# Token experts cut into full 128-column blocks, and three pieces of the step's order moved

## The chip, the cores and the metric

The kernel is one launch on the 8 cores of one Trainium2 chip. Each core holds 8 of the 64 images and runs the same program on them; no core waits for another. The metric is the device time of the slowest core in microseconds (us). Engines are called as in the profile: PE is TensorE (PEld its weight loads), DVE is VectorE, ACT is ScalarE, POOL is GpSimd, SP issues most transfers.

## The reference

An image of 224x224 is cut into 196 patches of 16x16. All sizes below are per image; D = 192, 12 heads of 16.

```
h = patches @ W                                        # tokens, 196 x 192
h = h + inner_model(layernorm(h))                      # a 16x16 model per head, one gradient step, then applied to q
h = h + token_experts(layernorm(h))                    # this change
h = h + causal_attention(layernorm(h))
h = h + soft_experts(layernorm(h))                     # 64 experts over 1024 slots

def token_experts(x):                                  # 4 experts, 192 -> 192 -> 192
    logits   = x @ router_w + router_b                 # 196 x 4
    dispatch = one_hot(argmax(softmax(logits)))        # one expert per token
    hid = gelu(x @ w1[e] + b1[e])                      # for all 4 experts e
    y   = hid @ w2[e] + b2[e]
    return sum_e(dispatch[:, e] * y[e]) + x
```

All four experts are computed for every token and the chosen one is picked by a multiplication with a 0/1 column. Everything is float32.

## The kernel before

The time has three parts: the token stages (embedding, inner model, token experts) up to about 217 us, then attention with the dispatch to the soft experts, then the soft experts. The change lies in the first part and in the passage to the second, where the token experts of the last two images are interleaved with the first attention work.

**Steps.** The token stages are a software pipeline over images. Step k handles three images: the front f = k (embedding, layernorm, first projections), the middle m = k - 1 (the inner model: gradient, new weights, their output), and the token experts n = k - 2. Each engine has its own written order (`body(f, m, n)`, once per engine) and works through it strictly in that order; engines meet by semaphores. A scheduler plays no part. Steps 1 to 4 also hold pieces of preparation for attention: on DVE `attention.prepare` between `normalise(f)` and `new_w1(m)`, on POOL in steps 2 and 3 a root. Steps 5 to 7 are free of these.

**The inner model's chain in a step.** DVE scales the kept activations (`x_hat`, L802), POOL and DVE alternate over the gradient's input (`gamma2_xh`, `less_target` L818, `g_xh`, `grad_in` L823 to L829, with `coefficient` L809 to L813 beside them), PE multiplies (`gradient`, L472), DVE makes new weights (`new_w1`, L835 to L842), PE applies them (`zbar`, L482), ACT squares, DVE sums (`zbar_variance`, L775), POOL takes a power (`zbar_root`, L332, 98x24), DVE scales (`normalise_zbar`, L853), PE turns and projects (`turn_zb`, `project_out`, L91, L495 to L501), DVE adds to h (L859) and takes the statistics for the token experts of the next step (`m_layernorm`).

**The token experts.** Features lie on 96 partitions in two chunks (DC = 2, DP = 96), with a 97th row of ones in the first chunk that carries the biases. PE turns the normalised tokens (`m_turn_x`, L91 into bank YB), ACT copies them to `m_xnT`, PE makes the logits (`router`, L516) and for each expert `hidden` (L527: 4 matmuls of 196 columns, weights 96 or 97 rows by 96 columns) into HB[0] or HB[1], ACT applies gelu (L696), PE makes `output` (L541: 4 matmuls of 192 columns, stationary 98 tokens wide) into YB, and DVE adds it through the 0/1 column (`add_expert`, L908). `choose` (L887 to L897) turns logits into the 0/1 columns by eight small DVE operations. YB holds turned tokens, logits and all four outputs by turns, so that each `output` waits for the `add_expert` before it.

A float32 matmul shows in the records as two passes, a turn (transpose) as one. So L527 of one expert is 8 records, and L541 too.

A matmul's rows and columns say which part of the 128x128 array it takes: up to 32, up to 64 or all rows, and the same for the stationary's columns. Before, the token stages use the whole array only; attention has 32-row pieces (L1466, three at a time, one after another in the program) and 32-column pieces (L1496), and the soft experts have 64-row halves (L2253), issued in turn for rows 0 to 63 and 64 to 127.

## Time and profile before

| | us |
|---|---|
| median of 3 runs | 764.68 (763.45 to 766.02) |
| the profiled execution | 763.0 |
| its span, slowest core (core 0) | 760.8 |
| spans of the 8 cores | 751.9 to 760.8 |
| mean granted clock of the cores | 0.942 to 0.958 |
| PE busy, core 0 | 690.4 (91%) |
| DVE busy | 454.1 (60%) |
| ACT busy | 311.9 (41%) |
| POOL busy | 172.9 (23%) |

PE is busy nine tenths of the time, but a share over the whole span says little about one stage: in the token stages some waits stand on PE in each step, and what one of them costs is read from the step. The granted clock is the share of 2.4 GHz that TensorE was given; it has two levels, 1.2 and 2.4 GHz. In the first 300 us of core 0 it falls to the lower one seven times for 3 to 17 us.

### The profile page before, as it was taken

What the parts mean: (1) busy time and instruction counts of PE and PEld (TensorE: products, weight loads), DVE (VectorE), ACT (ScalarE), POOL (GpSimd) and SP (SyncE); (2) the same over time, 40 slices, a digit from 0 to 9 for tenths busy, and PEclk for the clock granted to TensorE, in tenths of its full rate; (3) what the DMA queues carried; (4) which work ended last, traced back from release to release, by engine and by line L of the source; (5) the groups of instructions that cost most, each with busy time, mean ns of one, the idle gap of its engine ahead of it and who ended that gap; (6) DMA issues with size and microseconds to landing.
All of it is one profiled execution on the core that took longest, in us unless ns stands there. A gap on an engine that the chain in (4) does not pass through costs nothing.

```text
span 760.8 us, 13595 instructions; the slowest of 8 cores (751.9 to 760.8 us)
## 1 busy us (share of the span) xinstructions
PE 690.4 (91%) x5160; PEld 603.7 (79%) x5160; DVE 454.1 (60%) x1416; ACT 311.9 (41%) x854; POOL 172.9 (23%) x174
## 2 busy tenths in 40 slices
PE   4587999999988989999999999987889989999995
PEld 3456887888887767888878788776879989999995
DVE  5347567665776455888888888768553323423326
ACT  1132333343331633666666666575433323132211
POOL 2342653554342000111111111011100111001112
PEclk9867998999999877999999999999779999999999
DMA  8300000000000045000101010110675999999422
GB/s 196 69 1 11 12 1 12 12 1 1 0 2 0 1 144 179 2 32 12 43 1 44 1 43 2 43 42 1 183 233 142 273 277 310 299 291 300 102 63 64
DMA packets 44858, 65.50 MB, mean 86 GB/s; under 512 B 2641, under 2 KB 35191, under 8 KB 44504
## 3 DMA queue, kind: packets, MB, share of 16 engines
q1 hardware_dynamic: 35210, 58.19, 26.7%
q10 hardware_dynamic: 9584, 6.45, 4.2%
q8 instruction: 41, 0.67, 0.4%
q14 instruction: 23, 0.19, 0.1%
HBM read 50.84 MB, written 7.50 MB: 77 GB/s over the span
## 4 chain that ended last, share of the span: by engine, by line
PE 64%; DVE 19%; DMA 5%; POOL 4%; ACT 4%; issue 3%; SPq 0%; POOLq 0%; DVEq 0%; ACTq 0%
PE psum L2278 7%; PE psum L2247 5%; PE psum L2287 5%; PE psum L1553 5%; PE psum L440 5%; PE psum L1409 4%; PE psum L527 4%; PE psum L1599 4%; DMA expw_x<-slots 3%; PE psum L541 3%; PE psum L2253 3%; PE psum L1479 2%; PE psum L1466 2%; ACT ad_weights L1699 2%; PE psum L91 2%
## 5 line engine op out<-in xcount | busy, mean ns | idle before, releaser
L2356 ACT ACTIVATE exp_hid<-psum,expw_vectors 128x128 f32<-128x128 f32 x192 | 51.4, 399 | 111.2 <-PE psum L2253 111.2
L1699 ACT ACTIVATE ad_weights<-psum,ad_npk 98x98 f32<-98x98 f32 x192 | 56.2, 397 | 30.0 <-DVE ad_npk L1845 29.9
L1355 POOL TENSOR_TENSOR ad_s_rstd<-ad_s_veps,ad_mhalf 128x2 f32<-128x2 f32 x32 | 22.6, 707 | 178.9 <-DVE ad_s_veps L1939 178.9
L2211 POOL TENSOR_TENSOR exp_y_tile<-exp_y_tile,exp_b 128x768 f32<-128x768 f32 x14 | 23.2, 1680 | 153.7 <-DMA exp_y_tile<-exp_y 153.7
L527 PE MATMUL psum<-tm_m_xnT,tm_moe 97*96 97x196 f32 (+1 forms) x256 | 54.2, 365 | 0.0
L2396 DVE COPY exp_y<-psum 128x384 f32<-128x384 f32 x32 | 17.9, 558 | 60.6 <-PE psum L2278 60.6
L1553 PE MATMUL psum<-ad_d_xnT,ad_phi 96*128 96x196 f32 x256 | 52.5, 352 | 0.6 <-ACT ad_d_xnT L1726 0.6
L1599 PE MATMUL psum<-ad_d_xn,ad_d_weights 98*128 98x193 f32 x256 | 49.5, 336 | 1.6 <-ACT ad_slot_in L1746 1.6
L541 PE MATMUL psum<-tm_moe,tm_hidT 97*98 97x192 f32 (+1 forms) x256 | 47.5, 327 | 1.1 <-DVE tm_logits L882 1.1
L527 PEld LDWEIGHTS psum<-tm_m_xnT,tm_moe 97*96 97x96 f32 (+1 forms) x256 | 45.3, 182 | 2.7 <-issue 0.3
L332 POOL TENSOR_TENSOR tm_zrstd<-tm_zvar,tm_mhalf 98x24 f32<-98x24 f32 x8 | 33.3, 4162 | 60.3 <-DVE tm_zvar L777 60.3
L2287 PE MATMUL psum<-exp_y_tile,mix_weights 128*98 128x193 f32 x256 | 46.3, 330 | 0.7 <-DVE exp_acc L2413 0.7
L1599 PEld LDWEIGHTS psum<-ad_d_xn,ad_d_weights 98*128 98x128 f32 x256 | 42.2, 192 | 5.7 <-issue 4.4
L1553 PEld LDWEIGHTS psum<-ad_d_xnT,ad_phi 96*128 96x128 f32 x256 | 44.7, 201 | 2.1 <-ACT ad_d_xnT L1726 0.8
L2278 PE MATMUL psum<-expw_w,exp_hid 128*128 128x192 f32 x264 | 46.1, 328 | 0.0
L541 PEld LDWEIGHTS psum<-tm_moe,tm_hidT 97*98 97x98 f32 (+1 forms) x256 | 41.6, 166 | 4.7 <-issue 4.5
L440 PE MATMUL psum<-tm_w_in,tm_xnT 96*98 96x384 f32 (+3 forms) x128 | 43.1, 492 | 2.1 <-DVEq L976 2.1
L2278 PEld LDWEIGHTS psum<-expw_w,exp_hid 128*128 128x128 f32 x264 | 43.2, 190 | 0.5
L2287 PEld LDWEIGHTS psum<-exp_y_tile,mix_weights 128*98 128x98 f32 x256 | 41.0, 165 | 2.3 <-issue 1.0
L1842 DVE TENSOR_REDUCE ad_peak<-psum 98x9 f32<-98x882 f32 x32 | 34.4, 1074 | 8.3 <-PE psum L1470 8.3
L1409 PE MATMUL psum<-ad_w_in,ad_xnT 96*98 96x192 f32 (+3 forms) x128 | 38.1, 432 | 0.0
L1746 ACT ACTIVATE ad_slot_in<-psum,ad_s_shift,ad_s_rstd 128x192 f32<-128x192 f32 x64 | 29.7, 526 | 19.9 <-POOL ad_s_shift L1369 19.9
(247 smaller groups left out, 1482.4 us busy)
## 6 DMA issues: line engine op xcount, KB each, us to landing
expw_w<-in_soft_w SPq DMA_DIRECT2D x23, 1152.0 KB, 14.8
exp_w<-in_soft_w SPq DMA_DIRECT2D x9, 1152.0 KB, 13.1
expw_x<-slots SPq DMA_DIRECT2D x16, 384.0 KB, 12.9
exp_y_tile<-exp_y ACTq DMA_DIRECT2D x64, 96.0 KB, 7.9
slots<-ad_slot_in SPq DMA_DIRECT2D x7, 768.0 KB, 3.2
tm_xp<-in_patches SPq DMA_DIRECT2D x8, 196.0 KB, 2.6
out<-exp_acc SPq DMA_DIRECT2D x8, 147.0 KB
tm_moe<-in_moe SPq DMA_DIRECT2D x1, 1155.0 KB
```

Source lines behind the costliest of these rows:

```text
L440: mm = nc.tensor.matmul(o, xnT[f.b][0:K, c, t * TP:(t + 1) * TP], w_in[0:K, c, lo:hi], start=c == 0, stop=c == 1)
L527: mm = nc.tensor.matmul(HB[e % 2][0:DP, o * TOKENS:(o + 1) * TOKENS], w_1[0:K, c, e, o * DP:(o + 1) * DP], m_xnT[0:K, c], start=c == 0, st ...
L541: mm = nc.tensor.matmul(YB[0:TP, t * D:(t + 1) * D], hidT[e][0:K, c, t * TP:(t + 1) * TP], w_2[0:K, c, e], start=c == 0, stop=c == 1)
L1409: mm = nc.tensor.matmul(o, xnT[0:K, c, t * TP:(t + 1) * TP], w_in[0:K, c, lo:hi], start=c == 0, stop=c == 1)
L1553: mm = nc.tensor.matmul(ps[0:128, cols_bank(n, q), s * TOKENS:(s + 1) * TOKENS], phi[:, c, (2 * q + s) * 128:(2 * q + s + 1) * 128], d_xnT ...
L1599: mm = nc.tensor.matmul(ps[0:128, sums_bank(n, q), s * (D + 1):(s + 1) * (D + 1)], d_weights[q % 2][:, t, s * 128:(s + 1) * 128], d_xn[n % ...
L1699: ins = nc.scalar.activation(weights[:, j, columns], ps[0:TP, j, columns], ACT.Exp, bias=npk[:, h, t:t + 1])
L1842: nc.vector.tensor_reduce(peak[:, group, 2:2 + CAUSAL // TP], ps[0:TP, 0:GH, 0:CAUSAL].rearrange("p h (b k) -> p h b k", k=TP), AX_X, ALU. ...
L2247: nc.tensor.matmul(out_at(m, e), w_1[k % W1_BUFS][:, e, m * 128:(m + 1) * 128], xT_a[k % 2][:, e], start=m == 0, stop=False, skip_group_ch ...
L2278: mm = nc.tensor.matmul(ps[0:ROWS, bank, parity * D:(parity + 1) * D], hid[k % 2][:, m, e], w_2[k % W2_BUFS][:, e, m], start=m == 0, stop= ...
L2287: mm = nc.tensor.matmul(ps[0:TP, bank, t * (D + 1):(t + 1) * (D + 1)], mix_weights[:, n, tile, tokens], y_tile[tile % Y_BUFS][:, n], start ...
L2356: ins = nc.scalar.activation(hid[k % 2][:, m, e], ps[0:128, HIDS[e], m * ROWS:(m + 1) * ROWS], ACT.Gelu, bias=b_1[:, k * GE + e, m:m + 1])
```

## The change

**Blocks.** The four experts' 4 x 192 hidden features are laid out as six blocks of 128 columns: blocks 0, 2, 3, 5 (`WHOLE`) are the first 128 features of an expert, blocks 1 and 4 hold the last 64 features of two experts side by side. The input's 192 features are split 128 + 64 in place of 96 + 96; the last 64 stand twice, on partitions 0 to 63 and 64 to 127. So `hidden` is six matmuls over 128 rows (L542) and six over 64 rows (L536), the latter issued in pairs for the lower and the upper half of the rows, which write to different banks. `outputs` makes two experts at a time: four matmuls over 128 rows (L599) and four over 64 rows, again in pairs (L604), into YB and one of the HB banks.

**Biases.** The rows of ones go. The first bias is an operand of gelu, now six of 128x196 in place of four of 96x392. The router's bias is added when DVE reads the logits. The second bias becomes a small matmul of its own (`bias`, L585: 4 rows, the turned 0/1 columns times b2), for which PE turns the 0/1 columns (`turn_chosen`, L577) and ACT copies them, and one more DVE addition (`add_bias`).

**Order.** On PE all of `hidden` but its last third comes before `router` and `gradient`, the last third right behind `gradient`; `turn_chosen` stands ahead of `project_z`; `bias` and the first `outputs` stand ahead of `turn_zb`, the second `outputs` behind `project_out`; `project_kl` goes to the end of the step. On DVE `new_w1` moves ahead of `normalise(f)` and the preparation pieces, `read_logits` and `choose` behind them, `less_target` ahead of `coefficient`, `zbar_variance` ahead of `residuals`, and the last two `add_expert` stand behind `m_layernorm`. On ACT the squares and the copy of `z_out` are parted. The weights come in one transfer of 128 rows in place of two.

On PE, one full step from `gradient` to the next step's first matmul (tm_m_xnT are the turned tokens, tm_hidT the hidden features, tm_moe the experts' weights, tm_zb the inner model's output before it is turned). Before:

```order
L472 MATMUL psum<-tm_g,tm_k 97x96 x4
L541 MATMUL psum<-tm_moe,tm_hidT 98x192 x4
L91 MATMUL psum<-ident,tm_xn 96x98 x4
L527 MATMUL psum<-tm_m_xnT,tm_moe 96x196 x4
L482 MATMUL psum<-tm_w_1n,tm_qT 98x96 x4
L440 MATMUL psum<-tm_w_in,tm_xnT 98x384 x4
L541 MATMUL psum<-tm_moe,tm_hidT 98x192 x4
L527 MATMUL psum<-tm_m_xnT,tm_moe 96x196 x4
L541 MATMUL psum<-tm_moe,tm_hidT 98x192 x4
L440 MATMUL psum<-tm_w_in,tm_xnT 98x204 x4
L91 MATMUL psum<-ident,tm_zb 96x98 x4
```

And now, over the same stretch:

```order
L484 MATMUL psum<-tm_g,tm_k 97x96 x4
L536 MATMUL psum<-tm_m_xnT,tm_moe 128x196 x2
L542 MATMUL psum<-tm_m_xnT,tm_moe 128x196 x2
L494 MATMUL psum<-tm_w_1n,tm_qT 98x96 x4
L91 MATMUL psum<-ident,tm_xn 96x98 x4
L577 MATMUL psum<-ident,tm_chosen 4x98 x2
L452 MATMUL psum<-tm_w_in,tm_xnT 98x384 x4
L585 MATMUL psum<-tm_moe,tm_chosenT 98x192 x2
L599 MATMUL psum<-tm_moe,tm_hidT 98x192 x4
L604 MATMUL psum<-tm_moe,tm_hidT 98x192 x4
L91 MATMUL psum<-ident,tm_zb 96x98 x4
```

Between the new weights' product (L482, now L494) and the front's projection (98x384) the turn of the 0/1 columns (L577) is new, and the projection of 204 columns is gone from here.

On DVE, from the front's statistics to the sums over the inner model's output (tm_xn are the front's normalised tokens, tm_logits and tm_chosen belong to the choice of experts, tm_zvar to the inner model). Before:

```order
L882 COPY tm_logits<-psum 98x8
L82 TENSOR_SCALAR tm_xn<-h,tm_mv,tm_rstd 98x192 x2
L835 TENSOR_REDUCE tm_gsum<-psum 97x12
L842 TENSOR_TENSOR tm_w_1n<-tm_ttt_weights,tm_gc 97x192
L887 TENSOR_REDUCE tm_top<-tm_logits 98x2
L894 TENSOR_TENSOR tm_chosen<-tm_chosen,tm_left 98x2
L876 TENSOR_TENSOR tm_acc<-h,tm_m_xn 98x384
L908 SCALAR_TENSOR_TENSOR tm_acc<-psum,tm_chosen,tm_acc 98x192 x2
L775 TENSOR_REDUCE tm_zvar<-tm_zsq 98x24
```

And now:

```order
L907 TENSOR_REDUCE tm_gsum<-psum 97x12
L914 TENSOR_TENSOR tm_w_1n<-tm_ttt_weights,tm_gc 97x192
L82 TENSOR_SCALAR tm_xn<-h,tm_mv,tm_rstd 98x192 x2
L954 TENSOR_TENSOR tm_logits<-psum,tm_moe 98x8
L960 TENSOR_REDUCE tm_top<-tm_logits 98x2
L967 TENSOR_TENSOR tm_chosen<-tm_chosen,tm_left 98x2
L847 TENSOR_REDUCE tm_zvar<-tm_zsq 98x24
```

The new weights stand first, and the sums over the inner model's output no longer stand behind an addition of an expert.

The core of the diff:

```
-            transposes_pe(nc, m_xn, YB, ident, m_xnT_psum)
+            for t in range(TT):
+                a_at, b_at = (slice(c * TOKENS + t * TP, c * TOKENS + (t + 1) * TP) for c in range(2))
+                nc.tensor.transpose(YB[:, a_at], m_xn[:, t, 0:KA], ident[0:TP, 0:TP])
+                nc.tensor.transpose(YB[:, b_at], m_xn[:, t, D - 2 * KB:D], ident[0:TP, 0:TP])
+                mm = nc.tensor.transpose(YB[0:KB, b_at], m_xn[:, t, KA:D], ident[0:TP, 0:TP])
+            mm.then_inc(m_xnT_psum, 1)
+
+        def hidden_pairs(pairs):
+            for i in pairs:
+                for half in range(2):
+                    rows = slice(half * KB, (half + 1) * KB)
+                    nc.tensor.matmul(block_out(2 * i + half), w_1b[rows, i], m_xnT[rows, 1],
+                                     start=i % 2 == 0, stop=False, skip_group_check=True)
+
+        def hidden_blocks(blocks):
+            for b in blocks:
+                mm = nc.tensor.matmul(block_out(b), w_1a[:, b], m_xnT[:, 0], start=False, stop=True, skip_group_check=True)
+            mm.then_inc(hid_psum, 1)
+
+        def hidden(n):
+            pe.wait_ge(m_xnT_done, 2 * n.n + 1)
+            if n.n is not FIRST:
+                pe.wait_ge(y_used, n.n * Y_USES)
+            hidden_pairs((0, 1))
+            hidden_blocks((0, 2))
+            hidden_blocks((1, 3))
...
+        def last_hidden(n):
+            pe.wait_ge(gelu_done, n.n * BLOCKS + 4)
+            hidden_pairs((2,))
+            hidden_blocks((4,))
+            hidden_blocks((5,))
+
+        def turn_chosen(n):
+            pe.wait_ge(moe_steps, n.n * MOE_STEPS + CHOSEN_STEPS)
+            pe.wait_ge(logits_read, n.n + 1)
+            for t in range(TT):
+                mm = nc.tensor.transpose(YB[0:EXPERTS, t * TP:(t + 1) * TP], chosen[:, t], ident[0:TP, 0:TP])
+            mm.then_inc(logits_psum, 1)
+
+        def bias(n):
+            pe.wait_ge(m_xnT_done, 2 * n.n + 2)
+            pe.wait_ge(gelu_done, n.n * BLOCKS + 5)
+            for t in range(TT):
+                mm = nc.tensor.matmul(HB[0][0:TP, t * D:(t + 1) * D], chosenT[:, t * TP:(t + 1) * TP], moe_part["b_2"][0:EXPERTS],
+                                      start=t == 0, stop=True, skip_group_check=True)
+            mm.then_inc(y_psum, 1)
+
+        def outputs(n, pair):
+            if pair == 0:
+                pe.wait_ge(gelu_done, n.n * BLOCKS + 6)
+            else:
+                pe.wait_ge(y_used, n.n * Y_USES + 2)
+            shared = (1, 4)[pair]
+            places = ((YB, WHOLE[2 * pair]), (HB[1 - pair], WHOLE[2 * pair + 1]))
+            for out, b in places:
+                for t in range(TT):
+                    nc.tensor.matmul(out[0:TP, t * D:(t + 1) * D], hidT[:, b, t * TP:(t + 1) * TP], w_2[:, b],
+                                     start=t == 0, stop=False, skip_group_check=True)
+            for t in range(TT):
+                for half, (out, b) in enumerate(places):
+                    rows = slice(half * KB, (half + 1) * KB)
+                    mm = nc.tensor.matmul(out[0:TP, t * D:(t + 1) * D], hidT[rows, shared, t * TP:(t + 1) * TP], w_2[rows, shared],
+                                          start=False, stop=True, skip_group_check=True)
+            mm.then_inc(y_psum, 1)
...
 (DVE, body)
+            if m is not None: less_target(m)
             if m is not None: coefficient(m, late)
-            if m is not None: less_target(m)
             if m is not None: grad_in(m, late)
             if f is not None and f.n is not FIRST: layernorm(f, early)
-            if n is not None: read_logits(n)
+            if m is not None: new_w1(m, late)
             if f is not None and f.n is not FIRST: normalise(f)
             for piece in PIECES.get(step, ()):
                 attention.prepare(dve, piece)
-            if m is not None: new_w1(m, late)
+            if n is not None: read_logits(n)
             if n is not None: choose(n, moe)
...
```

## Rows read from the trace of the kernel before

**Rows 1.** Chain of waits, core 0, 142 to 193 us: start us, us, what.

```profile
142.70 0.53 DVE tm_xh L802 x2
...
167.45 0.53 DVE tm_xh L802 x2
...
175.03 1.52 PE psum L541 x8
...
178.92 2.59 PE psum L440 x8
181.51 1.31 PE psum L541 x8
182.82 1.34 PE psum L527 x8
...
185.46 1.39 PE psum L440 x8
...
188.49 1.31 PE psum L501 x8
...
192.18 0.53 DVE tm_xh L802 x2
```

**Rows 2.** Timeline, PE, step 6: start us, us, engine, line, what, records [idle before].

```profile
168.89 0.54 PE L91 MATMUL psum<-ident,tm_m_xn 98*96 98x98 f32 x4 [0.55 <-DVE tm_m_xn L82]
...
170.01 0.85 PE L516 MATMUL psum<-tm_moe,tm_m_xnT 97*98 97x4 f32 x8
...
170.72 2.89 PE L527 MATMUL psum<-tm_m_xnT,tm_moe 97*96 97x196 f32 x16
...
173.85 0.93 PE L472 MATMUL psum<-tm_g,tm_k 98*97 98x96 f32 x8 [0.24 <-DVE tm_g L829]
```

**Rows 3.** Timeline, DVE and POOL, step 6.

```profile
175.63 0.67 DVE L82 TENSOR_SCALAR tm_xn<-h,tm_mv,tm_rstd 98x192 f32<-98x192 f32 x2 [0.74 <-POOL tm_rstd L332]
176.22 0.35 DVE L835 TENSOR_REDUCE tm_gsum<-psum 97x12 f32<-97x192 f32 x1
...
177.38 0.36 DVE L842 TENSOR_TENSOR tm_w_1n<-tm_ttt_weights,tm_gc 97x192 f32<-97x192 f32 x1
177.66 0.15 DVE L887 TENSOR_REDUCE tm_top<-tm_logits 98x2 f32<-98x8 f32 x1
...
179.03 0.16 DVE L894 TENSOR_TENSOR tm_chosen<-tm_chosen,tm_left 98x2 f32<-98x2 f32 x1
...
181.27 4.16 POOL L332 TENSOR_TENSOR tm_zrstd<-tm_zvar,tm_mhalf 98x24 f32<-98x24 f32 x1 [5.67 <-DVE tm_zvar L777]
...
191.44 0.74 DVE L908 SCALAR_TENSOR_TENSOR h<-psum,tm_chosen,tm_acc 98x192 f32<-98x192 f32 x2
```

**Rows 4.** Timeline, PE, where 32- and 64-row pieces and turns stand.

```profile
255.94 1.50 PE L527 MATMUL psum<-tm_m_xnT,tm_moe 97*96 97x196 f32 x8
257.37 0.76 PE L1466 MATMUL psum<-ad_qkT 32*98 32x98 f32 x12
258.05 0.47 PE L1470 MATMUL psum<-ad_mask_qk,ad_ident_b 98*98 98x98 bf16 x6
...
570.01 1.61 PE L2253 MATMUL psum<-exp_xT_b,expw_w 64*128 64x128 f32 x24
571.55 4.17 PE L2278 MATMUL psum<-expw_w,exp_hid 128*128 128x192 f32 x24
575.56 0.60 PE L2225 MATMUL psum<-ident,expw_x 128*128 128x128 f32 x4
```

**Rows 5.** Timeline of step 2's preparation piece and of step 4's beginning.

```profile
65.55 3.06 DVE L1292 TENSOR_REDUCE ad_phi_sum<-ad_slot_in 96x8 f32<-96x512 f32 x3
...
114.30 0.61 DVE L802 TENSOR_TENSOR tm_xh<-tm_zt,tm_grstd 98x192 f32<-98x192 f32 x2
...
117.05 0.54 PE L91 MATMUL psum<-ident,tm_m_xn 98*96 98x98 f32 x4 [1.76 <-DVE tm_m_xn L82]
...
118.87 5.52 PE L527 MATMUL psum<-tm_m_xnT,tm_moe 97*96 97x196 f32 x16
```

More of the change, by code:

```diff
@@ L209, in token_stages @@
     left = sb("left", [TP, TT])
-    hidT = [sb(f"hidT{e}", [DP + 1, DC, TOKENS]) for e in range(EXPERTS)]
+    hidT = sb("hidT", [128, BLOCKS, TOKENS])
+    chosenT = sb("chosenT", [EXPERTS, TOKENS])
     acc = sb("acc", [TP, TT, D])
@@ L583, in _ @@
         att.fold_shift()
+        hidden(before)
         router(before)
-        hidden(before, 0)
         pe.wait_ge(acts_in_done, IMAGES)
         att.turn_x(0)
-        hidden(before, 1)
         gradient(last)
+        last_hidden(before)
         att.project_v(0)
-        output(before, 0)
         att.project_qk(0, 1)
-        hidden(before, 2)
         zbar(last)
+        turn_chosen(before)
         att.project_qk(0, 0)
-        output(before, 1)
-        hidden(before, 3)
-        output(before, 2)
+        bias(before)
+        outputs(before, 0)
         turn_zb(last)
@@ L601, in _ @@
         project_out(last)
-        output(before, 3)
+        outputs(before, 1)
         pe.wait_ge(zbT_done, IMAGES)
@@ L607, in _ @@
         m_turn_x(last)
+        hidden(last)
         router(last)
-        hidden(last, 0)
-        hidden(last, 1)
         att.turn_x(1)
         att.turn_scores(0, 0)
-        hidden(last, 2)
+        last_hidden(last)
         att.scores(0, 1)
-        hidden(last, 3)
-        output(last, 0)
+        turn_chosen(last)
         att.project_v(1)
         att.values(0, 0)
-        output(last, 1)
+        bias(last)
         att.turn_scores(0, 1)
-        output(last, 2)
+        outputs(last, 0)
         att.scores(0, 2)
@@ L624, in _ @@
         att.project_qk(1, 0)
-        output(last, 3)
+        outputs(last, 1)
         att.turn_scores(0, 2)
         att.scores(0, 3)
-        pe.wait_ge(y_used, EXPERTS * IMAGES)
+        pe.wait_ge(y_used, Y_USES * IMAGES)
         att.project_qk(1, 1)
@@ L763, in _ @@
     def _(dve):
-        for rows in (xnT[0], xnT[1], qT, m_xnT, *hidT):
+        for rows in (xnT[0], xnT[1], qT):
             nc.vector.memset(rows[DP:DP + 1], 1.0)
@@ L1000, in _ @@
         att.rotate_terms(0, 0)
-        add_expert(before, 1, moe)
+        add_bias(before, moe)
         normalise_zbar(last)
         att.rotate_sums(0)
-        add_expert(before, 2, moe)
+        add_expert(before, 0)
+        add_expert(before, 1)
         att.qkT_half(0)
```

202 lines of the change are left out of this document (117 added, 85 removed).

## The prediction, before the changed kernel had run

> **What bounds the kernel now.** I read the spans of the cores first, then the chain of waits over the token stages, then the timeline of one of its steps, and last the places where smaller pieces of TensorE's array are used. The change lives in the token stages and in the passage to attention; what follows keeps its work and can only start earlier or later.
>
> One step, from the scaling of the kept activations to the next, takes 192.18 - 167.45 = 24.73 us [rows 1]. It has two halves. In the first, DVE and POOL pass the inner model's gradient to and fro and PE waits a little: 0.55 us ahead of the turned tokens and 0.24 us ahead of the gradient [rows 2]. In the second, from 175.03 to 188.49 + 1.31 = 189.80 us, the chain lies on PE alone without a gap [rows 1]; the inner model's own path (sums, 4.16 us of POOL's power [rows 3], scaling) runs beside it and is ready just before PE turns its output. So PE's work counts fully behind the front's projection (L440, 178.92), and less ahead of it, where the DVE chain sets the time.
>
> **The change part by part: PE's work per image.** Prices: an output of one expert is eight passes in 1.31 us, 0.164 each; hidden eight in 1.34, 0.167 each [rows 1]; the router 170.72 - 170.01 = 0.71 [rows 2]. Before: hidden 32 passes 5.34, output 32 passes 5.24, router 0.71, four turns 0.34; together 11.6 us.
>
> After: hidden has 12 full passes (2.0) and 12 half-row passes. Whether two halves share the array is shown by L2253: 24 passes of 128 columns in 571.55 - 570.01 = 1.54 us, 0.064 each [rows 4]; a pass of 192 columns takes 0.164, so one of 128 alone would take some 0.11. Pairs run together, so the 12 cost as six: 1.0. Outputs have 16 full passes (2.62) and 16 half-row passes as eight (1.31). The second bias is four passes (0.66). Six turns in place of four cost 0.65, since four 128-column turns take (0.60 - 0.27 of tail, over three) 0.11 each [rows 4]. Router 0.7, turned choice 0.2. That is 9.1 us, 2.5 less.
>
> But each passage between whole array and smaller rows costs. L527's eight passes from 255.94 would end their stream at 257.28; the 32-row pieces start at 257.37, 0.09 later. L2278, behind the halves, takes 575.56 - 571.55 = 4.01 us for 24 passes that stream 24 x 0.1625 = 3.90, so its first pass is 0.1 longer [rows 4]. The price of one passage is thus near 0.2 us; its bounds are 0 (hidden under a wait of PE) and 0.3 (both ends slow). After has 12 an image: in and out of the pairs in hidden, last_hidden, both outputs, of the router's 64 rows, and of the bias's four rows. 12 x 0.2 = 2.4 us. So PE's work per image falls by only 0.1 us; the pairing pays for its own passages and no more.
>
> The Trainium skill has a rule that speaks against the change: in "TensorEngine Tiling (Array Packing)", section Tiling Modes, it says that changing the tiling mode drains the engine, while different tiles run in parallel, up to twofold for rows of 64 or less. The 0.09 us gap agrees with the drain and L2253 with the twofold. By the twofold alone the sum per image would be 2.5 us less, by both it is 0.1 less.
>
> **The change part by part: one step.** I work it in three stretches.
>
> Scaling to gradient: before 173.85 - 167.45 = 6.4 us. Now less_target no longer waits behind the coefficient, so the gradient's input would be ready some 0.4 us earlier. But PE comes later: project_kl (1.39) now stands behind the last outputs, and PE must do it, project_q (1.34), two embed halves (0.65 each), the turns (0.65), hidden (2.0 of eight full and four paired passes, plus two passages, 2.4) and router (0.7 plus two passages, 1.1) before the gradient: 8.2 us. Its start lies two additions of 0.74 [rows 3] and 0.1 before the scaling. 8.2 - 1.6 = 6.6: 0.2 later. The 0.55 us wait is gone, filled by project_kl.
>
> Gradient to the front's projection: before 178.92 - 173.85 = 5.07, all PE work. Now the turned choice stands ahead of the projection, and the choice comes behind the new weights and the front's tokens on DVE: gradient 0.93 [rows 2], new weights 177.74 - 176.22 = 1.52, tokens 0.59 (175.63 to 176.22), logits 0.2, choice 179.19 - 177.66 = 1.53 [rows 3], the turn itself 0.25, some 0.1 of semaphores: 5.1, against 4.9 on the same footing (the chain dates a pass by its end, 0.16 later). So 0.2 later. PE has only last_hidden (1.4), zbar (0.69) and four turns (0.34) to do behind the gradient, and so waits near 0.4 us for the new weights and 1.2 us for the choice. Queued behind that wait are the projection, then all the outputs; everything at the step's end waits for it.
>
> Projection to the next scaling: before 192.18 - 178.92 = 13.26. Now projection 2.59, bias 0.66 and two passages 0.4, outputs 1.97 and 0.36, turn 0.34 and 0.1, project_out 1.32 and 1.31, outputs 2.33, then two additions 1.48 and 0.1 of semaphores: 12.96, or 0.3 earlier. zrstd is off this path: its sums start earlier, since an addition of 0.74 no longer stands ahead. The extra add_bias on DVE (0.56, as the 98x384 forms) lies beside PE's outputs.
>
> Sum for a step: +0.1 us, so steps 5 to 7 give +0.3.
>
> **The special steps.** Step 1: the pieces (some 1.9 us) now stand behind the new weights, but PE then waits for POOL where project_kl used to be; bounds -1.9 and 0, taken -1.0. Step 2: the piece (3.06 us and a fourth part of 1.0 [rows 5]) delays the choice in place of the new weights; the projection follows the piece's end by 2.0 instead of 3.0 us, the piece starts 1.5 later, the gradient 1 to 2 earlier; bounds -2 and +1.3, taken -0.5. Step 3: a piece of 1.1, moved likewise, 0. Step 4 was 28.3 us long (142.70 - 114.30, less 0.1 since the chain dates a start that much later), because PE waited 1.76 us (POOL's root stood ahead of the tokens' root) and its clock then was at the lower level: 16 passes took 5.52 us [rows 5] instead of 2.89 [rows 2]. project_kl fills this wait now. 24.8 and 1.0 of its piece is 25.8: -2.5. The passage to attention: the last outputs are 1.0 longer and one addition (0.74) more stands behind them, against 0.74 earlier sums: +1.0. First loads and fewer row memsets lie beside the first transfers: 0, bounds -0.3 and +0.3. Sum -2.7 us.
>
> **The clock.** In place of the wait at a step's beginning stands one before the turned choice: 1.2 us in steps 5 to 7, 2.3 in steps 3 and 4. Before, 1.76 us of idle PE ahead of an almost empty router was followed by the lower level, 0.55 us was not. One such fall costs 5.52 - 2.89 = 2.6 us on hidden and 0.6 on the gradient, 3.2. I take one and a tenth of them for the slowest core: +3.5.
>
> Sum: -2.7 + 3.5 = +0.8 on the execution of 763.0 us (span 760.8 and 2.2 around it). That execution lies 1.7 under the median of the runs, so 763.0 + 0.8 + 1.7 = 765.5.
>
> **Rivals.**
> Faster, no fall of the clock: -2.7 alone, 762.0; and if the passages cost nothing, the six of a step that lie behind the projection (2 of bias, 4 of outputs) give back 1.2 us in six steps, 7 us: 755. For it: the 1.2 us wait is nearer to 0.55 than to 1.76 only by a little more than half. The Trainium skill's twofold (the section named above) without its drain would be this case. Against: the 0.09 us stands in the rows.
> Slower, the wait for the choice: if PE's idle time before the turned choice lets the clock fall in each of steps 3 to 7, five falls of 3.2 are 16 us, less 2.7: 764.7 + 13 = 778; two or three of them already give 768 to 772. The point from which it decides is the second fall on one core, since the slowest of eight sets the time. For it: two waits (0.4 and 1.2) stand within 3 us of each other, with short work between. Against: PE is dense before and behind.
> Slower, halves one after another: 0.33 to 0.67 more in each of four places, 2.0 us a step, 12 us: 777. Against it stands L2253.
>
> **How the numbers follow.** A difference under 0.3% (2.3 us) can't be told from none. No change (762.4 to 767.0): 0.38. Faster: 0.28, from the case without a fall together with step 1 or the passages at their lower bounds. Slower: 0.34, of which 0.31 is the clock and 0.03 the halves. The likeliest case's own range is 762 to 769. The range leaves out a tenth on either side: 756 (most of the passages hidden) to 774 (three to four falls).
>
> **What would show it.** Right: L536 and L604 in half of their passes' time; a gap of 0.09 and a first pass 0.1 longer at each passage; PE idle ahead of L577 by 1.2 us in steps 5 to 7 and by over 2 in steps 2 to 4, released by DVE's choice; steps of 24.8 us at full clock; a granted clock that falls behind L577's wait, not at a step's beginning. Wrong: steps of 23.5 us or less (passages or the wait overrated), or the chain running over POOL's power.

## The result

The changed kernel takes 773.82 us (median of 4 runs, 773.55 to 774.17), the kernel before, timed beside it, 764.07. The ratio is 1.0134 with a 95% interval of 1.011 to 1.0157: slower by 1.3%. In some executions the cores of one die show a lower clock and take longer; the times and ratios below leave these executions out, and where such an execution was traced, cores of the other die are read. The spans of the eight cores went from 751.9 to 760.8 us up to 764.0 to 771.9, their mean granted clocks from 0.942 to 0.958 down to 0.920 to 0.932. The forecast was no change, 765.5; the time lies at the upper end of the range (756 to 774), and the sign was missed.

Two words: a fall is a stretch in which the granted clock is at the lower level, and "the passage" below is the stretch of time to attention; the passages of an image, as in the prediction, are PE's changes between whole array and smaller rows.

The program has marks that both kernels share: the scalings of the kept activations (`tm_xh`), the first normalised tokens for the dispatch (`ad_d_xn`) and the first gelu of the soft experts. Cut at these marks, the medians over the eight cores are, in us:

| kernel | start | step 1 | 2 | 3 | 4 | 5 to 7, each | passage | attention | soft experts | median span |
|---|---|---|---|---|---|---|---|---|---|---|
| before | 30.3 | 25.1 | 29.0 | 26.6 | 27.3 | 24.73 | 83.0 | 266.2 | 193.2 | 757.0 |
| changed | 30.0 | 26.9 | 33.1 | 26.6 | 29.7 | 23.75 | 91.3 | 265.9 | 193.6 | 767.8 |

The medians are taken column by column, so a row does not add up to its span. The change gains 0.98 us in each step that has no preparation piece, and loses 1.9, 4.1 and 2.4 us in steps 1, 2 and 4 and 8.3 us in the passage, from the last scaling (218.4 on core 0) to the dispatch. The cores spread: before, the passage takes 79.4 to 89.1 us and step 4 25.7 to 28.3, by where falls come; in the changed kernel the passage takes 89.6 to 91.3. What lies behind the passage is as it was.

Rows of the view by windows, columns: window, its us, then busy us and count of PE, PEld, DVE, ACT, POOL, then the granted clock, DMA share and GB/s. First the kernel before, core 0, a steady step and the passage:

```profile
167.40:192.10 24.70, 23.66 (x149) 20.97 (x148) 15.98 (x57) 9.36 (x19) 11.87 (x8) 1.00 0.00 1
...
216.80:297.80 81.00, 72.51 (x511) 59.08 (x512) 45.75 (x144) 29.71 (x72) 10.14 (x10) 0.85 0.25 76
```

and the changed kernel, core 0:

```profile
170.90:194.60 23.70, 22.50 (x150) 18.24 (x149) 16.91 (x58) 9.51 (x22) 12.14 (x7) 1.00 0.00 1
...
218.40:309.70 91.30, 79.97 (x519) 61.34 (x520) 46.94 (x146) 31.54 (x81) 9.90 (x9) 0.76 0.22 68
```

In the steady step PE's work falls by 1.16 us (23.66 to 22.50) at a clock of 1.00 in both, and PE's idle time stays near 1.0 to 1.2 us. In the passage idle time grows by 2.8 us (81.0 - 72.51 = 8.5 to 91.3 - 79.97 = 11.3), but PE's busy time by 7.5, with the clock down from 0.85 to 0.76: most of the loss is work at the lower level.

**Step 6 of the changed kernel**, PE, core 0, timeline (start us, us, engine, line, what, records, [idle before and its releaser]); it answers [rows 1, 2]:

```profile
179.65 0.93 PE L494 MATMUL psum<-tm_w_1n,tm_qT 97*98 97x96 f32 x8 [0.23 <-DVE tm_w_1n L914]
...
181.89 0.33 PE L577 MATMUL psum<-ident,tm_chosen 98*4 98x98 f32 x2 [0.97 <-DVE tm_chosen L967]
182.06 2.75 PE L452 MATMUL psum<-tm_w_in,tm_xnT 97*98 97x384 f32 x8
184.74 0.89 PE L585 MATMUL psum<-tm_moe,tm_chosenT 4*98 4x192 f32 x4
185.56 1.54 PE L599 MATMUL psum<-tm_moe,tm_hidT 128*98 128x192 f32 x8
187.03 0.90 PE L604 MATMUL psum<-tm_moe,tm_hidT 64*98 64x192 f32 x8
187.85 0.54 PE L91 MATMUL psum<-ident,tm_zb 98*96 98x98 f32 x4
...
190.84 1.47 PE L599 MATMUL psum<-tm_moe,tm_hidT 128*98 128x192 f32 x8
192.24 0.90 PE L604 MATMUL psum<-tm_moe,tm_hidT 64*98 64x192 f32 x8
193.06 1.63 PE L452 MATMUL psum<-tm_w_in,tm_xnT 97*98 97x204 f32 x8
```

The waits are 0.23 us ahead of the new weights' product (L494) and 0.97 ahead of the turned choice (L577), both released by DVE. From L577 on there is no gap to the step's end. Each start minus the one before gives a price: the bias (L585) takes 185.56 - 184.74 = 0.82 where four passes of 0.164 stream 0.66, the second whole-array outputs (L599) 192.24 - 190.84 = 1.40 for 1.31, the pairs behind them (L604) 0.82 for 0.66. Where a passage lies at a piece's end it costs 0.09 to 0.16, and the eight half-row passes go as four.

**Step 2**, core 2 (in both kernels as long there as the median). The kernel before, by windows:

```profile
54.30:83.20 28.90, 25.93 (x145) 22.99 (x144) 20.02 (x62) 9.04 (x19) 14.16 (x8) 0.88 0.03 8
```

The changed kernel, by windows:

```profile
55.70:88.80 33.10, 27.10 (x148) 20.29 (x147) 21.36 (x64) 11.38 (x25) 15.68 (x9) 0.85 0.03 7
```

and its timeline there, DVE, PE and at the end the next scaling; L1374 answers to L1292 in [rows 5]:

```profile
65.40 3.02 DVE L1374 TENSOR_REDUCE ad_phi_sum<-ad_slot_in 96x8 f32<-96x512 f32 x3
...
68.35 1.05 DVE L1374 TENSOR_REDUCE ad_phi_sum<-ad_d_weights 96x8 f32<-96x512 f32 x1
...
71.32 0.49 PE L577 MATMUL psum<-ident,tm_chosen 98*4 98x98 f32 x2 [4.91 <-DVE tm_chosen L967]
...
71.60 5.33 PE L452 MATMUL psum<-tm_w_in,tm_xnT 97*98 97x384 f32 x8
...
76.86 1.59 PE L585 MATMUL psum<-tm_moe,tm_chosenT 4*98 4x192 f32 x4
...
78.38 2.88 PE L599 MATMUL psum<-tm_moe,tm_hidT 128*98 128x192 f32 x8
...
82.02 0.54 PE L91 MATMUL psum<-ident,tm_zb 98*96 98x98 f32 x4
...
88.78 0.62 DVE L874 TENSOR_TENSOR tm_xh<-tm_zt,tm_grstd 98x192 f32<-98x192 f32 x2
```

DVE does the piece (to 69.40), then the choice, and PE stands idle for 4.91 us. The projection starts 71.60 - 55.72 = 15.9 us behind the scaling. Before it was 69.89 - 54.27 = 15.6, but with a fall of the level at the step's start, which the changed kernel has not. Behind the wait the level falls: L452 takes 5.33 us where step 6 has 2.75, L585 1.59 for 0.89, L599 2.88 for 1.54, and from the projection to the next scaling it is 17.2 us, where it was 83.24 - 69.89 = 13.4 before and is 12.6 in step 6. In steps 3 and 4 PE waits 2.10 us ahead of the turned choice; the 1.76 us at step 4's start [rows 5] are gone, as project_kl now fills them.

**The passage**, core 0. The kernel before, PE:

```profile
248.08 1.05 PE L516 MATMUL psum<-tm_moe,tm_m_xnT 97*98 97x4 f32 x8 [0.57 <-ACT tm_m_xnT L691]
248.99 5.52 PE L527 MATMUL psum<-tm_m_xnT,tm_moe 97*96 97x196 f32 x16
254.30 0.86 PE L91 MATMUL psum<-ident,ad_xn 98*96 98x98 f32 x4
```

and DVE:

```profile
249.41 0.16 DVE L882 COPY tm_logits<-psum 98x8 f32<-98x8 f32 x1
...
251.54 0.67 DVE L82 TENSOR_SCALAR ad_xn<-h,ad_mv,ad_rstd 98x192 f32<-98x192 f32 x2
```

The changed kernel, PE:

```profile
251.97 1.68 PE L536 MATMUL psum<-tm_m_xnT,tm_moe 64*128 64x196 f32 x8 [0.57 <-ACT tm_m_xnT L751]
253.58 2.98 PE L542 MATMUL psum<-tm_m_xnT,tm_moe 128*128 128x196 f32 x8
256.36 0.71 PE L557 MATMUL psum<-tm_moe,tm_m_xnT 128*98 128x4 f32 x4
...
260.50 0.77 PE L91 MATMUL psum<-ident,ad_xn 98*96 98x98 f32 x4 [2.89 <-DVE ad_xn L82]
```

and DVE:

```profile
257.65 0.17 DVE L954 TENSOR_TENSOR tm_logits<-psum,tm_moe 98x8 f32<-98x8 f32 x1 [4.84 <-PE psum L560]
...
259.79 0.66 DVE L82 TENSOR_SCALAR ad_xn<-h,ad_mv,ad_rstd 98x192 f32<-98x192 f32 x2
```

Cut where the last image's expert work begins (L516 at 248.08 before, L536 at 251.97 now), the stretch from there to the dispatch is, before and changed:

```profile
248.08:297.79 49.71, 46.57 (x330) 36.77 (x333) 23.28 (x74) 22.28 (x58) 2.09 (x3) 0.76 0.40 124
...
251.97:309.66 57.69, 51.66 (x328) 39.03 (x331) 23.30 (x73) 23.01 (x61) 2.08 (x3) 0.66 0.34 107
```

It is 8.0 us longer, 5.1 of them busy and 2.9 idle. The other 2.4 us of core 0's passage lie ahead of it, in a fall that this core had not before; over the eight cores that first stretch is no longer than it was (33.6 us as the median, 34.6 before).

For the last image PE now does two thirds of `hidden` ahead of the router, at the lower level. The logits, read at 249.41 before, are read at 257.65. On DVE the normalisation of the next attention image (L82) is queued behind the choice, and PE waits 2.89 us for it, where it waited for nothing. The level then stays low from 260.7 to 277.7; before, it was back from 255.4 to 275.9.

### The profile page after: what moved, and what is told of

It is laid out like the page before. It is cut to its first block, busy times and chain, and to the rows that moved or that the text cites. A ratio compares the mean times of both kernels' runs of the same rounds, so it can differ in the third digit from the quotient of the medians.

```text
span 771.9 us, 13605 instructions; the slowest of 8 cores (764.0 to 771.9 us)
## 1 busy us (share of the span) xinstructions
PE 694.8 (90%) x5160; PEld 589.9 (76%) x5160; DVE 459.1 (59%) x1419; ACT 313.7 (41%) x878; POOL 174.4 (23%) x174
## 4 chain that ended last, share of the span: by engine, by line
PE 72%; DVE 16%; DMA 4%; ACT 4%; issue 2%; POOL 2%; SPq 0%; POOLq 0%; DVEq 0%; ACTq 0%
PE psum L2360 7%; PE psum L2369 6%; PE psum L2329 5%; PE psum L452 5%; PE psum L1635 5%; PE psum L1491 4%; PE psum L1681 4%; PE psum L599 3%; PE psum L2335 3%; DMA expw_x<-slots 3%; PE psum L1561 3%; PE psum L1548 2%; PE psum L542 2%; ACT ad_weights L1781 2%; PE psum L604 2%
## 5 line engine op out<-in xcount | busy, mean ns | idle before, releaser
L1781 ACT ACTIVATE ad_weights<-psum,ad_npk 98x98 f32<-98x98 f32 x192 | 56.1, 397 | 33.7 <-DVE ad_npk L1927 33.6
L452 PE MATMUL psum<-tm_w_in,tm_xnT 96*98 96x384 f32 (+3 forms) x128 | 45.8, 512 | 2.7 <-DVEq L1056 2.1
L344 POOL TENSOR_TENSOR tm_grstd<-tm_gvar,tm_mhalf 98x24 f32<-98x24 f32 x8 | 33.3, 4161 | 23.0 <-DVE tm_gvar L849 23.0
L1561 PE MATMUL psum<-ident,ad_weights 98*98 98x98 f32 x288 | 36.1, 264 | 2.3 <-ACT ad_weights L1781 0.9
L452 PEld LDWEIGHTS psum<-tm_w_in,tm_xnT 96*98 96x98 f32 (+1 forms) x128 | 24.0, 197 | 18.4 <-issue 14.6
L1828 ACT ACTIVATE ad_slot_in<-psum,ad_s_shift,ad_s_rstd 128x192 f32<-128x192 f32 x64 | 29.7, 525 | 19.9 <-POOL ad_s_shift L1451 19.9
L2329 PE MATMUL psum<-exp_xT_a,expw_w 128*128 128x128 f32 x288 | 36.9, 288 | 0.7 <-ACT exp_hid L2438 0.7
## 6 DMA issues: line engine op xcount, KB each, us to landing
exp_w<-in_soft_w SPq DMA_DIRECT2D x9, 1152.0 KB, 13.1
tm_moe<-in_moe SPq DMA_DIRECT2D x1, 1259.0 KB, 13.4
```

The source lines that it names most:

```text
L344: nc.gpsimd.tensor_tensor(out[:], x[:], mhalf[:, 0:x.shape[1]], ALU.pow).then_inc(done, 1)
L452: mm = nc.tensor.matmul(o, xnT[f.b][0:K, c, t * TP:(t + 1) * TP], w_in[0:K, c, lo:hi], start=c == 0, stop=c == 1)
L1561: mm = nc.tensor.transpose(ps[0:TP, j, columns], weights[:, j, columns], ident[0:TP, 0:TP])
L1781: ins = nc.scalar.activation(weights[:, j, columns], ps[0:TP, j, columns], ACT.Exp, bias=npk[:, h, t:t + 1])
L2329: nc.tensor.matmul(out_at(m, e), w_1[k % W1_BUFS][:, e, m * 128:(m + 1) * 128], xT_a[k % 2][:, e], start=m == 0, stop=False, skip_group_ch ...
```

## The experiments

The theory after the result, W: the loss is made by the order alone, in three places where a wait of PE is new, and mostly by the fall of the level behind each wait: the choice behind the pieces (steps 2 to 4), the router behind `hidden` for the last image, and in step 1 the hole that project_kl left. The rival, L: the half-row pairs leave the array too empty for the upper level, wherever the waits are.

### Each place by itself, and all three

In PE's order for the last image:

```
         m_turn_x(last)
+        pe.wait_ge(m_xnT_done, 2 * last.n + 1)
+        router(last)
         hidden(last)
-        router(last)
```

> The changed kernel, but for the last image alone, in the passage to attention, PE does the router ahead of the hidden blocks, as the kernel before did. Theory W (the order makes new waits of PE, and the clock falls behind them): the logits then come some 4 us earlier, the wait of 2.89 us ahead of the turn of the second attention image goes, and most of the 17 us at the lower clock level behind it with it. The passage (from the last scaling of kept activations to the first image's dispatch), 91.3 us as the median of the cores, falls to 82 to 88, the time from 773.8 to 765 to 771. Rival L (the half-row pairs and small pieces themselves leave the array too empty, so the level falls whatever the waits are): the 2.89 us goes but the lower level stays, 771 to 774.

Measured: 763.86 us, ratio to the kernel before 1.001 (0.9994 to 1.0027); the changed kernel had 1.0134. The passage falls from 91.3 to 81.4. Both are a little less than W expected. In its trace (core 3) the attention tokens are turned without a wait, and the turn takes 0.50 us, at the upper level:

```profile
250.55 0.82 PE L557 MATMUL psum<-tm_moe,tm_m_xnT 128*98 128x4 f32 x4 [0.57 <-ACT tm_m_xnT L752]
...
256.06 0.50 PE L91 MATMUL psum<-ident,ad_xn 98*96 98x98 f32 x4
```

On DVE, in all steps with a piece:

```
-            for piece in PIECES.get(step, ()):
-                attention.prepare(dve, piece)
             if n is not None: read_logits(n)
             if n is not None: choose(n, moe)
             if m is not None: zbar_variance(m, late)
             if n is not None: residuals(n, moe)
+            for piece in PIECES.get(step, ()):
+                attention.prepare(dve, piece)
```

> The changed kernel, but in steps 1 to 4 DVE does the pieces of preparation behind the choice, the sums over the inner model's output and the residual sum, not ahead of the choice. Theory W: PE's wait ahead of the turned choice falls from 4.9 (step 2) and 2.1 us (steps 3 and 4) to about 1 us, and the level falls no more behind it; steps 2 to 4, 89.4 us together, take 76 to 81, and the time is 761 to 767. Rival L: the waits shrink, but the lower level comes all the same, steps 2 to 4 take 84 or more and the time is 768 to 772.

Measured: 757.11 us, ratio 0.9933 (0.991 to 0.9956). Steps 2 to 4 take 25.1, 23.8 and 23.8, 72.6 together; this and the time are less than W expected. Step 2 by windows (core 0):

```profile
56.80:81.90 25.10, 22.61 (x149) 18.20 (x148) 21.05 (x63) 11.58 (x26) 15.60 (x9) 1.00 0.03 9
```

and its two longest waits of PE, by the timeline:

```profile
68.29 0.33 PE L577 MATMUL psum<-ident,tm_chosen 98*4 98x98 f32 x2 [0.80 <-DVE tm_chosen L967]
...
75.17 0.54 PE L91 MATMUL psum<-ident,tm_zb 98*96 98x98 f32 x4 [0.84 <-DVE tm_zb L925]
```

The clock is 1.00 throughout, with the pairs as they were. Against this step the changed kernel's step 2 can be parted: scaling to projection 15.9 us instead of 68.46 - 56.8 = 11.7, which is the wait, 4.2; projection to scaling 17.2 instead of 81.9 - 68.46 = 13.4, which is the fall, 3.8. The passage of this run parts the same two prices, since it keeps the changed kernel's order there: from L536 to the dispatch four cores (1, 4, 5, 7) take 52.2 us at a clock of 0.77, with 7.5 us idle, and three (0, 2, 6) 58.1 to 59.0 at 0.63 to 0.64, with 6.0 idle. The fall is worth some 6 us; with the router first the same stretch took 47.0 to 50.2 us.

On PE, in step 1:

```
+            if n is None and f is not None: project_kl(f)
             if m is not None: turn_zb(m)
             if m is not None: project_out(m)
             if n is not None: outputs(n, 1)
-            if f is not None: project_kl(f)
+            if n is not None and f is not None: project_kl(f)
```

> The changed kernel, but where a step has no token experts (step 1) project_kl stands ahead of the turned output, as before. Theory W: the 1.9 us of PE's wait ahead of that turn in step 1 is filled, step 1 falls from 26.9 to 25.0 to 25.8 us and the time to 771.5 to 773. Rival L: nothing but a shift, 773 to 775.

Measured: 773.73 us, ratio 1.0134 (1.011 to 1.0158), as the changed kernel. Step 1 falls to 24.2, more than expected, but step 2 rises from 33.1 to 34.5: PE now waits 1.87 us for the tokens at its start. The edit moves the wait to the next step. By the medians step 3 is also 1.7 us shorter (24.9), yet the time stays; why, these runs do not settle. W's expectation for the time was missed.

> The three edits together. Theory W: steps 1 to 4 take 101 to 107 us instead of 116.3, the passage 82 to 88 instead of 91.3, the time 752 to 760, faster than the kernel before (764.1), since steps 5 to 7 are each 0.98 us shorter than before. Rival L: 766 or more.

Measured: 750.26 us, ratio 0.9829 (0.981 to 0.9848): faster than the kernel before by 1.7%, with the same blocks, pairs and passages. Steps 1 to 4 take 24.2, 26.6, 23.8 and 23.8, the passage 83.7. The passage is as W expected, the steps and the time lower, and L is refuted as a cause by itself. What the third edit adds to the other two is not shown: against the second experiment step 1 is 2.5 us shorter and step 2 1.5 longer, and no run has the first two alone.

### Where the 0.98 us of a steady step come from

The blocks of the changed kernel in the order of the kernel before (PE: router, `hidden`, gradient, the front's turn, last third of `hidden`, ..., project_kl, turned output; DVE: pieces, new weights, choice; the turned choice behind project_z):

```
-            if n is not None: turn_chosen(n)
             if f is not None: project_z(f)
+            if n is not None: turn_chosen(n)
             if n is not None: bias(n)
             if n is not None: outputs(n, 0)
+            if f is not None: project_kl(f)
             if m is not None: turn_zb(m)
 ...
-            if f is not None: project_kl(f)
```

> The blocks, pairs and biases of the changed kernel, but in the steps the order of the kernel before on PE, DVE and ACT as far as the new pieces allow: router ahead of hidden, the front's turn ahead of the last hidden, project_kl ahead of the turned output, on DVE new weights behind the pieces and the choice behind the new weights; the turned choice stands behind project_z. In the passage the router of the last image is first. Theory W (the waits came from the order, the blocks gain): steps 2 to 4 as before (82.9 us together, not 89.4), passage 81 to 84, steps 5 to 7 at 24.2 to 24.7, since the blocks save 2.5 us of passes, pay some 1.6 for twelve passages and 0.5 to 0.8 for PE's wait for the copy of the turned choice; time 758 to 764. Rival L (the blocks' pairs bring the lower level): steps 2 to 4 at 87 or more, time 768 or more.

Measured: 780.16 us, ratio 1.0224 (1.0201 to 1.0247), slower than both. Steps 2 to 4 take 91.4 us together. These are L's numbers, and W's were wrong. The trace (core 4) shows waits that neither had. By windows, over 28 us, a little more than a step:

```profile
150.00:178.00 28.00, 24.75 (x152) 19.71 (x151) 17.03 (x58) 9.86 (x24) 11.90 (x7) 0.94 0.03 9
```

and the four waits of PE in a later step, by the timeline:

```profile
176.53 0.30 PE L522 MATMUL psum<-ident,tm_m_xn 98*128 98x98 f32 x1 [0.86 <-DVE tm_m_xn L82]
...
181.47 0.93 PE L484 MATMUL psum<-tm_g,tm_k 98*97 98x96 f32 x8 [0.41 <-DVE tm_g L903]
183.99 0.54 PE L91 MATMUL psum<-ident,tm_xn 98*96 98x98 f32 x4 [1.58 <-DVE tm_xn L82]
...
191.39 0.89 PE L585 MATMUL psum<-tm_moe,tm_chosenT 4*98 4x192 f32 x4 [0.40 <-ACT tm_chosenT L765]
```

In the kernel before an expert's output (L541) stands between the gradient and the front's turn; here nothing does, PE reaches the turn 1.58 us before DVE has the tokens, and it waits 0.86, 0.41 and 0.40 elsewhere. In steps 5 to 7 the level falls in 22 of the 24 steps of the eight cores, and they take 27.7 us as the median; the two without one (step 5 of cores 5 and 7) have the same four waits and take 26.1, still more than the 24.73 before. What the blocks save in passes turns into waits, and behind these the level is mostly low; the same pairs at full level in the runs above say that it is not the pairs alone. Of the orders tried, the blocks pay only in those that fill PE. The opposite case, the blocks of the kernel before in the new order, was not run, so what the order would give by itself is open; before the run only the copy of the turned choice had been counted as a wait.

From here on the edits are made to the kernel with the three edits (750.26 us). `project_kl` ahead of the turned output in all steps:

```
             if n is not None: outputs(n, 0)
-            if n is None and f is not None: project_kl(f)
+            if f is not None: project_kl(f)
             if m is not None: turn_zb(m)
 ...
-            if n is not None and f is not None: project_kl(f)
```

> As the three edits together (750.3 us), with project_kl ahead of the turned output in all steps, as the kernel before had it. Theory W: 1.4 to 1.6 us more of PE's work stand between the projection and the step's end, and PE waits 0.5 to 0.9 us at the start of the next step where project_kl covered it: steps 3 to 7 rise from 23.76 to 24.9 to 25.4, time 756 to 762. Rival (the same work in another place): 750 to 752.

Measured: 757.07 us, ratio 0.9917 (0.9899 to 0.9935), as W expected. Steps 3 to 7 take 24.94 us, 1.18 more, at the upper level. The wait that project_kl covered is back at the step's start, beside the old ones (core 0):

```profile
116.73 0.33 PE L577 MATMUL psum<-ident,tm_chosen 98*4 98x98 f32 x2 [0.96 <-DVE tm_chosen L968]
...
132.41 0.30 PE L522 MATMUL psum<-ident,tm_m_xn 98*128 98x98 f32 x1 [0.85 <-DVE tm_m_xn L82]
```

So in this order the place of project_kl is worth 1.18 us a step, more than the 0.98 that the whole change gains there.

The choice ahead of the new weights:

```
+            if n is not None: read_logits(n)
+            if n is not None: choose(n, moe)
             if m is not None: new_w1(m, late)
             if f is not None and f.n is not FIRST: normalise(f)
-            if n is not None: read_logits(n)
-            if n is not None: choose(n, moe)
```

> As the three edits together (750.3 us), but DVE reads the logits and chooses ahead of the new weights. Theory W: the wait ahead of the turned choice goes, but the new weights come 1.7 us later, PE waits some 2 us in one piece ahead of their product, and the sums for POOL's power come 1 us later; steps 3 to 7 rise from 23.76 to 24.3 to 24.8, with falls of the level in some of them: 754 to 764. Rival (only the sum of the waits counts, 1.2 us before and about 2 now): 24.5 us a step without falls, 753 to 755.

Measured: 757.01 us, a single execution, so no ratio is given. On cores 0 to 3 of its trace steps 3 to 7 are 24.6 us long without a fall and 26.3 to 29.5 with one. PE of core 0, by the timeline:

```profile
144.48 0.93 PE L494 MATMUL psum<-tm_w_1n,tm_qT 97*98 97x96 f32 x8 [1.57 <-DVE tm_w_1n L916]
...
146.36 4.52 PE L452 MATMUL psum<-tm_w_in,tm_xnT 97*98 97x384 f32 x8 [0.44 <-ACT tm_xnT L712]
...
170.80 1.60 PE L494 MATMUL psum<-tm_w_1n,tm_qT 97*98 97x96 f32 x8 [1.56 <-DVE tm_w_1n L916]
```

One wait of 1.57 us in a step and one of 0.44, with the projection behind them partly at the lower level (4.52 us instead of 2.75). The changed kernel's 0.23 and 0.97 in one step were followed by none. The new weights ahead of the choice are thus worth 0.9 us in a step without a fall (24.6 against 23.76), and more in one with a fall.

The kernel before with the pieces moved, as near to the second experiment as its order allows:

```
-            for piece in PIECES.get(step, ()):
-                attention.prepare(dve, piece)
             if m is not None: new_w1(m, late)
 ...
             if m is not None: zbar_variance(m, late)
+            for piece in PIECES.get(step, ()):
+                attention.prepare(dve, piece)
```

> The kernel before, whole, with one edit: in steps 1 to 4 DVE does the pieces of preparation behind the sums over the inner model's output, not ahead of the new weights. Theory W: the waits of 0.9 to 2.5 us ahead of the new weights' product in steps 1 to 3 go; the 1.8 us at the start of steps 2 and 4 (POOL's root ahead of the tokens' root) stay, and with them some falls of the level: steps 2 to 4 take 77 to 81 instead of 82.9, time 758 to 762. If the gain is as large as in the changed kernel (16 us, to 748), then the pieces' place and not the change decides between the two kernels. Rival L says nothing on this one.

Measured: 762.6 us, ratio 0.9985 (0.9967 to 1.0003), no change. Steps 2 to 4 take 84.3 us together, and W, which expected 77 to 81, was wrong. Step 1 gains 2.3 us and step 3 1.5, but step 2 loses 1.9, step 4 1.1, and the passage 2.9; the passage lies within the spread of the cores before, and step 4 (28.4) is as long as on their longest (28.3). In step 2 the third output waits 1.73 us for the second expert's addition (74.01 on core 0), which now stands behind the piece, and the level falls behind that. So the gain of the second experiment belongs to the order of the changed kernel, in which DVE has no addition of an expert ahead of `normalise_zbar` but the bias.

### Attempts at more

Router first in every step, so that its 64-row passes lie beside the 64-row pairs:

```
-            if n is not None: hidden(n)
             if n is not None: router(n)
+            if n is not None: hidden(n)
```

> As the three edits together (750.3 us), and in every step PE does the router ahead of the hidden blocks: its 64-row passes then stand next to the 64-row pairs, so that two of the twelve passages of an image go. If a passage costs the 0.13 us that the trace of the changed kernel shows, steps 3 to 7 fall by up to 0.26 us (23.5) and the time to 748.5 to 750; if DVE's chain to the gradient decides, nothing: 750.3.

Measured: 748.46 us, ratio 0.9813 (0.9786 to 0.9839), which overlaps that of the three edits. Steps 3 to 7 fall by 0.10 us to 23.66, less than two passages; step 2 rises by 1.4.

The two projections parted:

```
+            if f is not None: project_z(f, (0,))
             if n is not None: turn_chosen(n)
-            if f is not None: project_z(f)
+            if f is not None: project_z(f, (1,))
 ...
-            if n is None and f is not None: project_kl(f)
+            if f is not None: project_kl(f, (0,) if n is not None else (0, 1))
             if m is not None: turn_zb(m)
 ...
-            if n is not None and f is not None: project_kl(f)
+            if n is not None and f is not None: project_kl(f, (1,))
```

> As the three edits together (750.3 us), with project_z's two halves parted by the turned choice, so that PE does the first half while DVE still chooses, and project_kl's two halves parted by the turned output, so that PE has work while POOL takes the power. Theory W: the wait of 0.97 us ahead of the turned choice goes and no other takes its place; steps 3 to 7 fall to 22.8 to 23.1 us, the time to 743 to 747. Rival (POOL's power of 4.4 us or the gradient's chain on DVE becomes the bound): only 0.2 to 0.5 us a step, 747.5 to 749.5.

Measured: 752.26 us, ratio 0.9855 (0.9812 to 0.9897). Steps 3 to 7 rise to 23.98 us. The wait of 0.97 went, but another had lain under it, for ACT's copy of the front's turned tokens:

```profile
113.74 1.53 PE L452 MATMUL psum<-tm_w_in,tm_xnT 97*98 97x384 f32 x4 [0.61 <-ACT tm_xnT L716]
```

and the half of project_kl ahead of the turned output adds 0.77 us at the step's end (120.56 - 119.79 in that trace). Both expectations were missed: the rival too had forecast a gain.

> The three edits, the router first in every step and the parted projections together. Theory W: steps 3 to 7 at 22.5 to 23.0 us, 742 to 746. Rival (a chain off PE is the bound by now): as with the parted projections alone, within 0.5 us.

Measured: 751.92 us, ratio 0.9859 (0.9836 to 0.9882), as the parted projections alone, with steps of 23.98: the rival's case.

The three edits, the router first, and project_kl parted in step 1 alone:

```
-            if n is None and f is not None: project_kl(f)
+            if n is None and f is not None: project_kl(f, (0,) if m is not None else (0, 1))
             if m is not None: turn_zb(m)
             if m is not None: project_out(m)
             if n is not None: outputs(n, 1)
             if n is not None and f is not None: project_kl(f)
+            if n is None and m is not None and f is not None: project_kl(f, (1,))
```

> The three edits, the router first in every step, and in step 1 project_kl's halves on either side of the turned output. Theory W: the wait of 1.9 us at the start of step 2 is halved, the fall behind it goes on most cores: step 2 from 28.0 to 25 to 26.5 us, time 745 to 748. Rival (the level in steps 1 and 2 hangs on the long waits before the gradient of step 1, not on this one): step 2 stays at 28, 748.5 to 750.

Measured: 746.61 us, ratio 0.9783 (0.9736 to 0.983). Step 2 falls from 28.1 (router first in every step) to 25.4, and both this and the time are as W expected. The median span of the traced cores, 738.6 us, is the lowest of all. Core 4 by windows, step 2 and a later one:

```profile
53.70:79.10 25.40, 21.91 (x137) 17.68 (x136) 19.82 (x59) 11.47 (x26) 12.22 (x8) 0.96 0.03 9
...
102.70:126.40 23.70, 22.57 (x151) 18.28 (x150) 18.17 (x59) 9.55 (x22) 14.93 (x8) 1.00 0.04 10
```

It is the best found, 2.2% under the kernel before, though its interval overlaps those of the three edits and of the router first.

## Why the prediction was wrong

**The price of a passage, mis-sized.** Taken as 0.2 us, twelve an image. PE's work per step fell by 1.16 us and not by 0.1, so the twelve cost 2.5 - 1.16 = 1.3 us together and not 2.4, or 0.11 each, if the 2.5 is right. What went wrong is the adding of two rows: 0.09 us from whole array to 32-row pieces (L527 to L1466) and 0.1 in the first pass behind the 64-row halves (L2278) were taken as the two parts of one passage. Each is a passage of its own, and 0.09 to 0.1 was its price. The passages in step 6 at 0.09 to 0.16 us agree with the drain that the Trainium skill names ("TensorEngine Tiling (Array Packing)", section Tiling Modes), and the eight half-row passes in 0.82 with its twofold (same page, section Overview).

**A steady step, missed by 1.1 us.** Forecast +0.1, measured -0.98. Two of the three stretches came out near: scaling to gradient 6.24 against 6.6, gradient to projection 4.96 against 5.1 (0.23 and 0.97 us of waits, against 0.4 and 1.2). The third, projection to scaling, took 12.6 by the starts used here, where the forecast's 12.96, dated by ends, is 13.1. On that footing ten of the twelve passages, four ahead of the gradient and six behind the projection, were each 0.09 us too dear: 0.9 of the 1.1 us. The same shows in `hidden` with the router (3.09 us from L536 to the gradient, against 3.5); the turns, too, were put too dear (0.50 against 0.65).

**The special steps, wrong in sign.** Step 1 was forecast at -1.0 and measured +1.9, step 2 -0.5 and +4.1, step 4 -2.5 and +2.4. Step 3 came out at 0 as forecast, but by luck: on core 2 a wait of 1.75 us with a short fall behind it (before) is balanced by one of 2.10 with a short fall (changed), and with the wait mended in the second experiment the step takes 23.8 us. In step 2 the stretch up to the projection was near (0.3 us later than before); the stretch behind it, forecast a little shorter, is 3.8 us longer. What failed is that the clock stood in one lump, "one and a tenth" falls of 3.2 us for the whole kernel, apart from the waits, and that no fall was set behind step 2's wait, which the list of signs had at "over 2" and the trace at 4.91. Steps 3 and 4, with 2.10 us each, had a short and a long fall. Step 1's loss has the same root: project_kl's going leaves 1.90 us of idle PE ahead of the turned output, and the level rises later (clock 0.56 in that window, core 0, against 0.66 before).

**The passage, mis-sized by 7.3 us.** Forecast +1.0, from the outputs behind project_out alone. That the router of the last image had moved behind `hidden`, and that on DVE an attention normalisation is queued behind the choice that needs the router's logits, stood in no term. The first experiment takes back 9.8 of the passage's 91.3 us and 10 us of time. This one term, put at its 8.3 us, would have moved the forecast to "slower".

That the time still lies inside the range owes to errors of opposite sign: steps 5 to 7 are 3.2 us shorter together than forecast, steps 1, 2 and 4 and the passage longer.

**The rivals.** The slower one, waits for the choice with a fall behind each, had the mechanism and, with "two or three" falls, 768 to 772 us. Its place was half right: falls came in steps 2, 3 and 4, not in 5 to 7, and its chance (0.31) was too low, since the waits of step 2 to 4 stood in its own estimate. The faster one's ground, cheap passages, held by half (0.11 us, neither 0.2 nor nothing); it was outweighed. The halves ran together, as forecast.

## What to carry to other kernels

A wait of PE has two prices, the time that it adds and the level that it may leave behind, and the second can be the larger (5.1 us of slower work beside 2.9 of idle PE behind the last image's first expert work); so follow each operation that the change makes PE wait for back to its own engine's queue, in every special step and in the tail, not in the steady step alone. When PE's work shrinks, the order must be mended with it: the same blocks were 2.2% slower than the kernel before in its order, and 1.7% faster in an order without the long new waits.

## What was not expected of the hardware

How small the waits are that go with a fall. Four of 0.86, 0.41, 1.58 and 0.40 us in a step went with a fall in 22 of 24 steps (27.7 us a step as the median, instead of 23.75) and with none in the other two, two of 0.23 and 0.97 with none, three of 0.23, 0.96 and 0.85 with none (`project_kl` ahead in all steps), and 1.57 with 0.44 in some steps and not in others, with the same instructions around them. So the waits of a step do not by themselves settle whether it falls. The Trainium skill's page "TensorE: Matmul & The Clock Gate", section "A second HAM failure mode: psum-queue depth-cycling", tells of a kernel in which short idles of PE between groups of matmuls send the level to and fro, so that throughput is lost between the bursts; the steps of 27.7 us agree with it.
